# Audio tower on one core: searches that wait tile by tile, a split block sum, and new engine orders

**Trace summary.** The page is one execution under the profiler, slowest core; times in us unless marked ns, Lnnn a source line. Parts: engine busy times, 40 slices in busy tenths (PEclk is TensorE's granted clock), DMA queues, the critical chain, the costliest instruction groups (busy, mean ns, idle before and its releaser), DMA issues.

```text
span 7670.6 us, 119476 instructions
## 1 busy us (share of the span) xinstructions
PE 5843.3 (76%) x34088; PEld 4674.3 (61%) x34088; DVE 6552.8 (85%) x25420; ACT 3693.0 (48%) x8286; POOL 2724.2 (36%) x3000
## 2 busy tenths in 40 slices
PE   6777887777887777788777778777778777778643
PEld 4656666666666666666666666666667666666422
DVE  2259898889998889989888989888989988899887
ACT  2434555544555554455554455554455555445321
POOL 2243333434333433333343433343333334343210
PEclk8888998888998888898888899888889988889765
DMA  2322222222222222232222222222222222222200
GB/s 72 96 79 72 90 83 74 66 72 69 88 85 80 73 68 72 74 90 83 74 65 74 69 88 85 81 71 70 70 76 87 86 73 66 72 70 88 72 2 4
DMA packets 342773, 562.02 MB, mean 73 GB/s; under 512 B 33728, under 2 KB 261792, under 8 KB 341664
## 3 DMA queue, kind: packets, MB, share of 16 engines
q10 hardware_dynamic: 152576, 357.68, 14.7%
q1 hardware_dynamic: 168992, 153.83, 7.3%
q0 software_dynamic: 20480, 41.98, 1.9%
HBM read 484.63 MB, written 68.74 MB: 72 GB/s over the span
## 4 chain that ended last, share of the span: by engine, by line
PE 44%; DVE 30%; ACT 12%; issue 6%; POOL 4%; ACTq 4%; DMA 0%; POOLq 0%; SPq 0%; DVEq 0%
DVE sorted L1245 10%; PE pS L560 10%; DVE work L1248 8%; PE pA L722 4%; PE pM L669 4%; PE pA L734 4%; PE pM L680 3%; DVE a L1248 2%; PE pS L541 2%; PE pS L594 2%; ACT lg L983 2%; DVE work L1236 2%; PE pD L780 2%; ACTq L350 2%; DVE work L1235 2%
## 5 line engine op out<-in xcount | busy, mean ns | idle before, releaser
L1245 DVE MAX8 sorted<-work 128x8 f32<-128x256 f32 x3072 | 1121.7, 414 | 7.4
L1248 DVE MATCH_REPLACE8 work<-sorted,work 128x256 f32<-128x256 f32 x2560 | 1026.5, 410 | 0.0
L560 PE MATMUL pS<-u_fm,wconv_s 128*128 128x315 f32 x3072 | 924.6, 450 | 1.6
L935 ACT ACTIVATE hid<-pM,expert 128x128 f32<-128x128 f32 x2176 | 622.4, 370 | 459.0 <-PE pM L669 457.0
L382 POOL TENSOR_TENSOR rstd<-vare,mhalf 128x5 f32<-128x5 f32 x160 | 188.9, 1181 | 1836.8 <-DVE vare L1081 1836.8
L669 PE MATMUL pM<-turned,expert 128*128 128x128 f32 x4352 | 599.7, 281 | 256.2 <-ACT turned L948 250.7
L472 POOL TENSOR_TENSOR lg<-lg,red 128x640 f32<-128x640 f32 x256 | 385.5, 1540 | 1091.5 <-DVE red L1206 1091.5
L669 PEld LDWEIGHTS pM<-turned,expert 128*128 128x128 f32 x4352 | 535.9, 192 | 345.9 <-issue 322.0
L560 PEld LDWEIGHTS pS<-u_fm,wconv_s 128*128 128x128 f32 x3072 | 599.1, 201 | 240.4 <-issue 35.4
L1283 DVE MATCH_REPLACE8 work<-sorted,work 128x128 f32<-128x128 f32 x2240 | 591.8, 277 | 0.0
L680 PE MATMUL pM<-expert,hid 128*128 128x128 f32 x4352 | 576.1, 275 | 0.0
(11 more groups left out here) (262 smaller groups left out, 14952.8 us busy)
## 6 DMA issues: line engine op xcount, KB each, us to landing
expert<-in_experts ACTq DMA_DIRECT2D x544, 578.0 KB, 3.9
ab<-decay_rows SPq DMA_DIRECT2D x384, 230.7 KB
rows<-routed_rows SPq DMA_DIRECT2D x128, 256.0 KB, 4.5
answer_rows<-turned ACTq DMA_DIRECT2D x256, 128.0 KB, 3.9
x_sb<-in_x SPq DMA_DIRECT2D x32, 256.0 KB
out<-hk SPq DMA_DIRECT2D x32, 256.0 KB
routed_rows<-un,slot POOLq DMA_INDIRECT x320, 2.3
rows<-answer_rows,slot POOLq DMA_INDIRECT x320, 2.6
```

The costliest lines, as they stand in the source:

```text
L560: last = nc.tensor.matmul(pS[:, 512 * (n % 3):512 * (n % 3) + HQ], wt, tap(d, i, half * HQ, HQ), start=(j == 0), stop=(j == len(blocks) - 1))
L935: last = nc.scalar.activation(hid[:, i % 2, j, :], pM[:, at:at + P], ACT.Gelu, bias=b1_of(i, j))
L1245: link(nc.vector.max(top, left), len(lists) - 1)
L1248: link(nc.vector.match_replace(left, top, left, GONE), n - 1)
```

**Old kernel.**

| | before |
|---|---|
| median of 3 runs | 7672.27 us (7671.2 to 7674.05) |
| profiled execution's time | 7672.43 us |
| its span in the trace | 7670.6 us |
| VectorE (DVE) busy | 6552.8 us, 85% |
| TensorE (PE) busy | 5843.3 us, 76% |
| ScalarE (ACT) busy | 3693.0 us, 48% |
| GpSimd (POOL) busy | 2724.2 us, 36% |
| chain that ended last | PE 44%, DVE 30%, ACT 12%, issue 6%, POOL 4% |

**Task.**

```python
h = dct_frames(x)                                      # (32, 626, 128)
h = h + mamba_both_ways(layernorm(h))                  # r = x + xo, layer norm, gain and offset inside
h = h + moe(layernorm(h))                              # 8 experts, top 2 of each token
h = h + window_attention(layernorm(h))                 # window of 8
h = h + pattern_ffn(layernorm(h))
# pattern_ffn:
input_acts = gelu(x @ input_patterns.T)                # 512 per token, the 64 largest are kept
process_acts = gelu(kept @ process_input_weights.T)    # 256, the 128 largest, softmax
agg = softmax(top) @ process_values
output_acts = gelu(agg @ output_input_weights.T)       # 512, the 64 largest are kept
out = kept @ output_patterns
```

**Modification.**

`take_top` waits for each tile's score itself, with a step boundary between tiles, where its caller waited for the group's last tile. The addition of the second direction to `ub` is two operations, for tiles 0 to 2 and 3 to 4, each with a signal of its own, and the BatchNorm statistics of `ub` are taken in the same two parts. All five order strings are new.

```diff
--- before.py
+++ after.py
@@ -79,7 +79,7 @@
     x_in=32, xT_ps=1, xT_sb=1, h_ps=1, h_sb=1, var1=3, rstd1=3, u_done=1, uT_ps=1, u_sb=1,
     dt_ps=1, dt_arg=3, dt_act=3, dA_ps=1, dA_sb=1, dA_out=16, ab0=48, ab1=48, ab2=48, ab3=48, proj_ps=HALF_UNITS, proj_sb=HALF_UNITS,
     scanned=12, mix_ps=12, m_done=12, y_ps=12, y_tmp=12, y_gated=2, pad_zero=1, y_sq=2,
-    o_ps=1, ub=3, dir_out=1, r_norm=1, attn_scaled=2, h1_done=1,
+    o_ps=1, ub=4, dir_out=1, r_norm=1, attn_scaled=2, h1_done=1,
 
     var2=1, rstd2=1, u2_done=1, u2T_ps=2, u2T_sb=2, gate_ps=1, gate_arg=1, gate_exp=1,
     chosen=1, rank_ps=1, tiles_done=1, slots_done=1, rows0=48, rows1=32, turned_ps=2, turned_sb=2,
@@ -94,15 +94,16 @@
 
 
 
-PE_ORDER = ("44444141212121113131113114113414113111111144311122143231142211121421121111241221122111411133121121112132"
-            "2142211231122122131114114141411114113141111141411142121112242241414242212211444443444434")
-ACT_ORDER = ("44441412121143113111111431314121141131111411431111243321224121112112421111112212114322344312214222212222"
-             "4144144441134312412441422242122441214221241241444444344243")
-DVE_ORDER = ("44421434224114211444444444444143444441444111131144414434444413111114111111131441444444441444444414")
-POOL_ORDER = ("2132313331112113211")
-
-
-SP_ORDER = ("1121212111111124")
+PE_ORDER = ("44444112412113112131111113111314311413111114114431124223142222111241111411222111111421112313122122111221"
+            "1221132113141112131111112411342414141144112114122412114122141242112411242111444344444344")
+ACT_ORDER = ("44441412121311411113121113131141311114111131411441234342122212112114121411211121211324234312242222121212"
+             "2414431442413424414242412212442221442111124241443444444324")
+DVE_ORDER = ("44444231442412111424444444444441443444441444111134414444344114431111141113141411144411444444441444444441"
+             "1")
+POOL_ORDER = ("2113233331112111321")
+
+
+SP_ORDER = ("1121121211211114")
 
 
 def merged(order, *stages):
@@ -421,7 +422,10 @@
             pool.wait_ge(G["dir_out"].s, G["dir_out"](b, 1))
             for d in range(2):
                 pool.wait_ge(G["ub"].s, G["ub"](b, d + 1))
-                nc.gpsimd.tensor_tensor(ub[:], ub[:], zs4[:, d, 0, :].rearrange("p (t d) -> p t d", t=TILES), ALU.add).then_inc(G["ub"].s, 1)
+                for tiles in ((range(TILES),) if d == 0 else groups):
+                    lo, hi = tiles[0], tiles[-1] + 1
+                    nc.gpsimd.tensor_tensor(ub[:, lo:hi], ub[:, lo:hi], zs4[:, d, 0, lo * P:hi * P].rearrange("p (t d) -> p t d", d=P),
+                                            ALU.add).then_inc(G["ub"].s, 1)
             yield
             normalized(pool, 0, 3, b, u, ub).then_inc(G["r_norm"].s, 1)
 
@@ -1073,6 +1077,9 @@
 
             for t in range(TILES):
                 last = nc.vector.bn_stats(stats[i][:, t, :], src[:, t, :])
+            gathered_moments(link, i, last, var)
+
+        def gathered_moments(link, i, last, var):
             link(last)
             for t in range(TILES):
                 last = nc.vector.bn_aggr(mv[i][:, t, :], stats[i][:, t, :])
@@ -1136,9 +1143,12 @@
             yield
             dve.wait_ge(G["o_ps"].s, G["o_ps"](b, 1))
             nc.vector.tensor_scalar(vare[0][:], pS[:, 2 * W:2 * W + 10], EPS, None, ALU.add).then_inc(G["var1"].s, 1)
-            yield
-            dve.wait_ge(G["ub"].s, G["ub"](b, 3))
-            moments(link, 0, ub, G["var1"])
+            for g, tiles in enumerate(groups):
+                yield
+                dve.wait_ge(G["ub"].s, G["ub"](b, 3 + g))
+                for t in tiles:
+                    last = nc.vector.bn_stats(stats[0][:, t, :], ub[:, t, :])
+            gathered_moments(link, 0, last, G["var1"])
             dve.sem_clear(link1)
 
         def dve_stage2(dve, b):
@@ -1226,12 +1236,15 @@
 
                 return [work[:, 0, :], work[:, 1, :], a2[:, spare:spare + 2, :].rearrange("p t n -> p (t n)")]
 
-            def take_top(tiles, src, k, work):
+            def take_top(tiles, src, k, work, shown):
 
                 n = len(tiles)
                 upper = [work[i][:, 0:NI // 2] for i in range(n)]
                 lower = [work[i][:, NI // 2:NI] for i in range(n)]
                 for i, t in enumerate(tiles):
+                    if i:
+                        yield
+                    dve.wait_ge(shown.s, shown(b, t + 1))
                     nc.vector.tensor_tensor(lower[i], src[:, t, 0:NI // 2], src[:, t, NI // 2:NI], ALU.min)
                     link(nc.vector.tensor_tensor(upper[i], src[:, t, 0:NI // 2], src[:, t, NI // 2:NI], ALU.max), n - 1)
                 link(nc.vector.memset(tick[:], 0.0))
@@ -1308,9 +1321,7 @@
 
             for tiles in groups:
                 yield
-                dve.wait_ge(G["a1_sb"].s, G["a1_sb"](b, tiles[-1] + 1))
-
-                yield from take_top(tiles, a1, K1, places(TILES - 2))
+                yield from take_top(tiles, a1, K1, places(TILES - 2), G["a1_sb"])
                 yield from select(tiles, G["sel1"])
             for g, tiles in enumerate(groups):
                 yield
@@ -1320,8 +1331,7 @@
 
             for tiles in groups:
                 yield
-                dve.wait_ge(G["a3_sb"].s, G["a3_sb"](b, tiles[-1] + 1))
-                yield from take_top(tiles, a1, K3, places(0))
+                yield from take_top(tiles, a1, K3, places(0), G["a3_sb"])
                 yield from select(tiles, G["sel3"])
             nc.vector.memset(tock[:], 0.0)
             dve.sem_clear(link4)
```

**After the run.** The kernel now needs 2.5% less time.

| | before | after |
|---|---|---|
| median, us | 7672.34 (7669.12 to 7679.49, 8 runs) | 7476.25 (7454.39 to 7496.67, 8 runs) |
| ratio | | 0.9745, 95% interval 0.9731 to 0.9758 |
| profiled execution, us | 7672.43 | 7475.42 |
| span of its trace, us | 7670.6 | 7473.5 |

The change saves 196 us, 2.55%.

What follows compares the result with a forecast made beforehand. The prediction took the seam to be bound by a chain through ScalarE, TensorE, ScalarE and VectorE. Finer tile waits gave 85 us, the split sum and other moves zero, the copy a few tenths: 7590 us, range 7495 to 7675 us.

Steps and rivals of the forecast that it cites:

- The other moves in the orders I can't sum; I count zero.: All other reorderings in the engines' order strings: effect not summable, counted as zero, with the range widened.
- The searches' waits for single tiles: At the seam, VectorE takes each tile when its Gelu ends; minima and maxima end about 2.7 us earlier, 85 us over 32 repetitions.
- The split sum: Block sum in two parts: shortens a 160.1 us wait, but most is waited for again; nothing counted directly.
- It may let GpSimd finish sooner and leave VectorE undisturbed: Possible side effect of splitting the block sum, on GpSimd and VectorE around the seam; no size counted.
- The last copy ahead of the scaling saves a few tenths.: In ScalarE's order, the last copy for the first score product precedes the scaling, saving a few tenths of a microsecond.
- The strongest way to the other side: New orders make TensorE or ScalarE wait mid-repetition, over 4 us each time: about 7720 us; chance of slower 0.13.

**Why the prediction was wrong.**

Here the seam is the passage from VectorE's last selection of one repetition to the first search round of the next; the front is the part of a repetition up to the end of the first block's projections.

**The main cause.** The change saved 196 us (7672.34 to 7476.25 us) where 82 us were forecast. The largest part comes from two edits in the order strings that the prediction counted as zero. One is VectorE's: the two steps that finish the decay rates stand ahead of a search round and of the expert ranks. The other is TensorE's and ScalarE's: the projections run ahead of the first selected tile's products. Put alone into the kernel before, these two took it from 7676.85 to 7554.91 us (122 us less), as much as all five new strings with the old code (118 us less).

Neither does it alone:

| kernel before, with | decay steps late | decay steps early |
|---|---|---|
| old front of TensorE and ScalarE | 7672 us | 7670 us |
| new front of TensorE and ScalarE | 7722 us | 7555 us |

From the changed kernel, undoing the first costs 193 us and undoing the second 237 us. With the new front and late decay steps ScalarE, whose order puts the decay rates' exponential ahead of every projection, waits 222.0 us in all for VectorE's argument; with early steps 49.9 us. With the early steps in the old front it begins the exponential no sooner, 34.8 us after the seam's first search round as before: a copy that waits for TensorE (111.0 us in all before, 112.7 us with the early steps) stands ahead of it in ScalarE's order. With both edits the exponential begins at 30.0 us, the copy of the decay rates at 49.3 us instead of 54.3 us, and VectorE reaches the first split of the pairs (the second search of the fourth block) at 62.0 us instead of 66.3 us. Its waits there (3.2 us a repetition) and at the first decay rows (1.8 us) shrink to 0.5 us and 0.1 us, and the repetition falls from 226.85 to 222.84 us.

**"The other moves in the orders I can't sum; I count zero."** This is the step that failed: the term counted as zero measured 118 us (all new strings with the old code). The trace of the kernel before had the rows for it: 93.3 us at the first split, 124.9 us at the decay rows and 129.6 us at the transposed inputs of the first block, each a wait of the engine that is busy 85% of the span. The prediction looked only at the two waits that the diff's code touches. What an order string moves can be written out by numbering each stage's steps, and the place of the decay steps shows then; that they need the front as well would hardly have been seen without a run.

**The searches' waits for single tiles: 85 us forecast.** The mechanism held; the size held only in the old orders, and partly by luck. Alone in the kernel before, these waits gave 94 us (ratio 0.9880, 0.9863 to 0.9898), and the mean seam fell from 19.37 to 16.67 us, by the 2.7 us forecast. The forecast took 2.7 us off every seam and kept the operations slow. Its seam had the first Gelu 2.7 us ahead of the third, at a mean granted clock of 0.87; in 15 of 27 steady seams of the kernel before the clock was 1.00 and the two were 1.8 us apart. With the tile waits alone, 12 of 27 seams took 14.9 us, with three of the six operations running freely, 9 took 17.1 us, and 6 took 18.6 to 19.2 us. In the changed kernel the seam fell only to 18.75 us, 0.6 us in each of 32 repetitions or 20 us, as the split sum and TensorE's lower clock (both below) took back the rest. There the tile waits pay at a second place, which the prediction did not name: with the new VectorE string, minima and maxima of single tiles of the output search fill the time in which it waited for the transposed inputs. That wait was 2.1 us in a steady repetition before, 2.1 us with the tile waits alone, 1.5 us with the new strings alone, and 0.1 us with both.

**The split sum: nothing forecast, or a little less.** It costs. In the old orders the whole code gave 55 us, the tile waits without the split 94 us; with the sum whole again, the changed kernel's time fell from 7476.25 to 7454.26 us. The reason is read from the timelines, at two seams with the granted clock at 1.00: with the statistics earlier, GpSimd reaches its long TENSOR_TENSORs 0.3 us after VectorE's first minimum begins instead of 1.2 us, and from the second operation on each takes 1.47 to 1.75 us, where without the split the second and third took 0.41 and 0.49 us. "It may let GpSimd finish sooner and leave VectorE undisturbed" had it the wrong way: GpSimd's series was brought forward into VectorE's operations. The cost shows at the full clock alone: there the changed kernel's seam takes 17.2 us, and 13.6 us with the sum whole (one of eight 17.0 us); with the clock lower in part, it takes 18.5 to 19.1 us, and 18.9 to 19.5 us with the sum whole. In the two profiled executions 3 of 28 seams were at the full clock, and 8 of 28 with the sum whole; whether the split has a part in that is not shown.

**"The last copy ahead of the scaling saves a few tenths."** At the full clock the first Gelu begins 8.25 us after the last selection in the changed kernel and some 8.3 us in the kernel before, so at most 0.1 us. Over all seams it begins later, at 10.2 us against 8.8 us: the seam now falls mostly into TensorE's lower clock (below).

**The strongest way to the other side,** a new wait in the middle of the repetition, did not occur in the change; with the new front alone it did (7722 us, close to the 7720 us named), on ScalarE.

**How the parts add up.** 122 us for the two edits and 94 us for the tile waits, each measured in the kernel before, make 216 us, and the changed kernel with the sum whole saves 223 us; the split gives 22 us of it back. That this fits so well is partly luck, as the parts are not the same in the changed kernel. A steady repetition there is 5.9 us shorter (226.85 to 220.95 us): VectorE waits 4.3 us less at the first decay rows and the first split, and 2.0 us less at the transposed inputs; the seam is 0.6 us shorter; and 0.8 us goes back in a new wait for TensorE's step sizes.

What stays open: what the other moves in the strings do one by one. With the old code, all new strings gave no more than the two edits (7554.20 and 7554.91 us), although they shorten the wait for the transposed inputs; their seam is longer, 19.71 us against 19.35 us. No run took these moves apart.

**What to carry to other kernels.**

In a pipeline with a fixed order on each engine, list every wait of the busiest engine, not only those that the code change touches, and ask which fixed neighbour holds each one up. Orders of different engines work in pairs: here a step brought forward on one engine was worth nothing, or cost 50 us, until the other engine's step was brought forward too. And before finishing another engine's work sooner, look at what that engine does next: here GpSimd's next operations were the ones that slow VectorE down.

**What the hardware showed that was not expected.**

**VectorE's two-input operations keep GpSimd's pace.** A minimum or maximum of 128x256 takes 0.41 to 0.50 us beside GpSimd's short TENSOR_SCALARs (0.44 us each) and 1.47 to 1.75 us beside its TENSOR_TENSORs of 1.36 to 1.60 us, while a MAX8, with one large input, keeps its 0.41 us beside them. The Trainium skill, page "SBUF — State Buffer", section "SBUF: two separate sides", says that a VectorE operation with two SBUF inputs and a GpSimd operation that reads SBUF lock a shared pair of ports, each for its whole instruction. The traces agree, with one VectorE operation for each GpSimd operation (1.47 us beside 1.43 us, 1.75 us beside 1.54 us). What matters for a schedule is then how long GpSimd's single instructions are.

**TensorE's clock at the seam decides what the finer waits are worth.** Granted clock (the third number from the right) of the changed kernel in the six microseconds before the first minimum of two seams:

```profile
2908.00:2914.00 6.00, 3.89 (x13) 2.37 (x14) 0.47 (x6) 3.84 (x14) 5.18 (x9) 0.73 0.22 58
5122.00:5128.00 6.00, 4.15 (x12) 1.45 (x10) 2.56 (x10) 3.96 (x11) 5.07 (x9) 1.00 0.36 99
```

The seam of the first took 19.1 us, that of the second 17.2 us. At the full clock (1.00, 2.4 GHz) the first Gelu comes some 2 us sooner than at the lower one, and VectorE's first operation slips in ahead of GpSimd's (0.57 us); in the changed kernel with the sum whole the first four do (0.41 to 0.58 us). From the last selection on, over 13 us, the mean granted clock was under 0.8 in 24 of 28 seams of the changed kernel, against 2 of 27 before; in many of these 24 it was 0.50 to 0.52, so TensorE was at 1.2 GHz nearly throughout. With all new strings and the old code it was under 0.8 in 25 of 28, but with only the two edits of the main cause in 2 of 28: other moves in the strings than these bring the lower clock. With the sum whole, the seams at full clock took 13.6 us (one 17.0 us) and the others 18.9 to 19.5 us. So the new orders give a part of the seam's gain back to the clock, and the spread of the changed kernel's times (7454 to 7497 us, against 7669 to 7679 us before) may come from how many seams fall at the lower clock; no run isolated that. In the ten microseconds before each of these two seams TensorE was busy alike (6.7 and 6.9 us), so what sets the clock there is not told by these rows.
